# The last feed-forward block of a two-layer transformer kernel, done tile by tile

## The chip, the cores and the metric

The kernel runs on the 8 cores of one Trainium2 chip. Every core runs the same program on its own inputs, and no core talks to another. The metric is the device time in microseconds (us) of the slowest core. The kernel before takes 139.52 us, the median of 3 runs (139.46 to 139.81).

## The reference, cut to what matters

The input x is 2 sequences of 1024 tokens with 256 channels. Two pre-norm layers follow each other, each an attention and a feed-forward part:

```python
x = x + linear_attention(layernorm(x))     # 8 heads of 32, relu on q and k
x = x + gated_ffn(layernorm(x))            # per token one of two experts, 256 -> 512 -> 256, gelu or relu
x = x + channel_attention(layernorm(x))    # 16 heads, softmax over 128x128 of channels, not of tokens
x = x + ternary_ffn(layernorm(x))          # 256 -> 1024 -> 256, exact gelu, weights rounded to -1, 0, 1
```

The change is about the last line. `_L1_ffn_ref` rounds w1 (1024x256) and w2 (256x1024) to ternary values, and computes `gelu(h @ w1q.T + b1) @ w2q.T + b2`. The output is the whole x, 2x1024x256 numbers of 32 bits.

## The kernel before, in words

A core holds one sequence (1024 tokens, 8 tiles of 128 tokens) and computes all of it up to the third line. The last two lines it finishes only for its own two tiles (OWN = 2), that is 256 tokens; four cores share a sequence.

All work is cut into items such as `K.0` or `h3.1`. Four strings of items, PE_ORDER, ACT_ORDER, DVE_ORDER and POOL_ORDER (L50 to L76), are written out by hand and say in which order each engine takes its items. Engines are tied together by semaphores alone: an item waits until what it reads is there. DMAs are issued by the sync engine, in program order.

Precision: products are done with numbers split in two parts of type fp32r, `hi + lo`. ScalarE writes hi, VectorE (or GpSimd) writes lo = value - hi, and TensorE adds up the products hi*hi, hi*lo and lo*hi. The ternary weights are exact, so the last block needs hi and lo of the moving or stationary activations only.

The items that matter here, in order of their tail of PE_ORDER:

- `U.a`, `o.a`: the end of the channel attention. `o.0` and `o.1` (L909) fill one bank for each own tile, VectorE adds it to x (L867).
- `heat.n`: products of a matrix of ones with itself, whose result nobody reads, 4 with 512 moving columns each (L933). `heat.1 heat.5` are ahead of the last norm's transpositions, `heat.2` behind them.
- `S.3.t`, `N.3.t`: statistics of own tile t (VectorE L692, L697; GpSimd L489, L495) and the normalized rows (VectorE L384).
- `T.3.t`: two 128x128 transpositions (L954), ScalarE writes their hi part (L555), VectorE the lo part (L706).
- `ft.j`: an eighth of the ternary weights (VectorE L884 and L886). The last of them, `ft.7`, is behind `T.3.1` in DVE_ORDER.
- `h3.j`, j = 0 to 3: TensorE multiplies two blocks of 128 hidden units with both own tiles at once, 256 moving columns: for each block 2 products with hi and 2 with lo (L918). The first one waits for the hi parts of both tiles. ScalarE then does two gelus of 256 columns (L653), VectorE the hi part (L892), and `lg.j` the lo part (`low_gelu`, L421).
- `y3.j`: for each own tile 2 products with hi and 2 with lo of 256 moving columns (the ternary w2); all four `y3` stand behind all four `h3`. After `y3.3` VectorE adds tile 0 and tile 1 to x (L899), and the sync engine stores each tile when it is added (L453).

TensorE takes each product as two instructions: a load of the 128x128 stationary operand (PEld in the profile) and the product itself (PE). A product of two operands in plain fp32 shows as two pairs.

Of the kernel before, what the change touches and what calls it, by code (L numbers as in the profile page):

```python
# [47 lines left out]


PE_ORDER = """  # L50
heat.0 wc.wk heat.4 T.0.0 T.0.1 wc.wq T.0.2 T.0.3 K.0 K.1 q.0 ks.0 X.0 K.2 K.3 q.1 ks.1 ks.2 ks.3 X.1 X.2 X.3 q.2 OT.0
vk q.3 M OT.1 pr.0 OT.2 pr.1 OT.3 pr.2 pr.3 T.1.0 T.1.1 H.0.0 H.0.1 H.0.2 H.0.3 H.1.0 T.1.2 H.1.1 H.1.2 Y.0.0 Y.0.1
T.1.3 H.1.3 H.2.0 Y.1.0 H.2.1 H.2.2 H.2.3 fs ws Y.1.1 vt.0 H.3.0 H.3.1 Y.2.0 vt.1 H.3.2 H.3.3 Y.2.1 Y.3.0 Y.3.1 G.0
RW.0 G.1 G.2 G.3 RW.1 kb.0 kb.1 kb.2 s.0 s.1 RW.2 t.0 RW.3 t.1 U.0 U.1 o.0 o.1 heat.1 heat.5 T.3.0 T.3.1 heat.2 h3.0
h3.1 h3.2 h3.3 y3.0 y3.1 y3.2 y3.3
"""
ACT_ORDER = """
W.wk T.0.0 T.0.1 T.0.2 W.wq R.0.0 K.0 R.0.1 T.0.3 K.1 q.0 W.w0a K.2 K.3 R.0.2 R.0.3 W.w0b q.1 W.w1a W.w1b xk q.2 OT.0
q.3 M pre.gelu.0 OT.1 OT.2 OT.3 fa.0 N.1.0 N.1.1 T.1.0 T.1.1 H.0.0 H.0.1 H.0.2 N.1.2 H.0.3 H.1.0 fa.1 T.1.2 N.1.3
W.wo3 fa.2 fa.3 H.1.1 T.1.3 H.1.2 H.1.3 H.2.0 H.2.1 H.2.2 W.wo0 W.k ws H.2.3 W.wo1 H.3.0 H.3.1 vt.0 R.2.0 H.3.2 H.3.3  # L60
vt.1 N.2.1 R.2.1 N.2.2 R.2.2 N.2.3 R.2.3 evG sx W.wo2 pre.exp.1 s.0 s.1 pre.gelu.2 t.0 evR t.1 U.0 U.1 T.3.0 T.3.1
h3.0 h3.1 h3.2 h3.3
"""
# [13 lines left out]


# [26 lines left out]
def transformer(nc, x_in, wk, wq, wv, wproj, w0a, w0b, w1a, w1b, wo, qk, qq, qv, f1, f2, columns, rows, bv,
                out):
    with ExitStack() as ctx:
# [551 lines left out]
        def _(dve):  # L659
# [16 lines left out]
            for item in DVE_PLAN:  # L676
# [209 lines left out]
                    nc.vector.scalar_tensor_tensor(t, r, thr[:, i:i + 1], below, ALU.is_gt,  # L886
                                                   ALU.subtract).then_inc(f_tern, 1)
                elif kind == "h3":
                    j, = at
                    fs = slice(2 * j, 2 * j + 2)  # L890
                    dve.wait_ge(h3_act, j + 1)
                    nc.vector.tensor_copy(gh[:, fs, :], gf[:, fs, :]).then_inc(h3_hi, 1)  # L892
# [8 lines left out]

        @block.tensor
        def _(pe):
# [18 lines left out]
            for item in PE_PLAN:  # L922
# [270 lines left out]
                                                for c in range(CH) for i in range(2)]).then_inc(o_filled, 1)  # L1193
                elif kind == "h3":

                    j, = at
# [4 lines left out]
                    for f in (2 * j, 2 * j + 1):
                        fs, bank = slice(f * P, (f + 1) * P), ps[:, (2 + j) % 4, f % 2 * GO:(f % 2 + 1) * GO]
                        add(bank, [(f1t[:, c, fs], xTh[:, c, pair(0)]) for c in range(CH)], first=True)
                        if j == 0 and f == 0:
                            pe.wait_ge(xT_lo, max(turned(("T", 3, p)) for p in range(OWN)))
                        last = add(bank, [(f1t[:, c, fs], xTl[:, c, pair(0)]) for c in range(CH)], last=True)
                    last.then_inc(h3_filled, 1)
                elif kind == "y3":
# [8 lines left out]
                    for t in range(OWN):  # L1217
                        last = add(ps[:, 4 + t, 0:C], [(gl[:, f, t * P:(t + 1) * P], f2t[:, f, :]) for f in (2 * j, 2 * j + 1)],
                                   last=j == F1T // 2 - 1)
                        if j == F1T // 2 - 1:  # L1220
                            last.then_inc(y3_filled, 1)


# [63 lines left out]
```

## Time and profile before

| | us |
|---|---|
| median of 3 runs | 139.52 |
| the profiled execution, whole time | 139.47 |
| its span on the slowest core, first to last instruction | 137.7 |
| TensorE busy (a modelled figure) | 129.9 |
| VectorE busy | 104.7 |
| ScalarE busy | 78.3 |
| GpSimd busy | 69.3 |

The granted TensorE clock was 0.998 to 1.000 of full speed on all cores, and the spans of the cores lie between 136.7 and 137.7 us. Time that the profiled execution needs outside the span is 139.47 - 137.7 = 1.8 us. Of the chain of waits that ended last, 84% is TensorE, 6% the load of x at the start, 3% VectorE, 2% GpSimd and 1% ScalarE.

### The profile page before, as it was taken

What the parts mean: (1) busy time and instruction counts of PE and PEld (TensorE: products, weight loads), DVE (VectorE), ACT (ScalarE), POOL (GpSimd) and SP (SyncE); (2) the same over time, 40 slices, a digit from 0 to 9 for tenths busy, and PEclk for the clock granted to TensorE, in tenths of its full rate; (3) what the DMA queues carried; (4) which work ended last, traced back from release to release, by engine and by line L of the source; (5) the groups of instructions that cost most, each with busy time, mean ns of one, the idle gap of its engine ahead of it and who ended that gap; (6) DMA issues with size and microseconds to landing.
All of it is one profiled execution on the core that took longest, in us unless ns stands there. A gap on an engine that the chain in (4) does not pass through costs nothing.

```text
span 137.7 us, 2459 instructions; the slowest of 8 cores (136.7 to 137.7 us)
## 1 busy us (share of the span) xinstructions
PE 129.9 (94%) x827; PEld 116.2 (84%) x827; DVE 104.7 (76%) x245; ACT 78.3 (57%) x147; POOL 69.3 (50%) x86
## 2 busy tenths in 40 slices
...
GB/s 112 202 300 273 326 358 309 312 5 7 0 2 19 271 234 361 264 0 0 0 0 5 0 2 0 0 5 0 0 0 0 5 0 0 0 0 2 7 0 76
DMA packets 3037, 11.91 MB, mean 86 GB/s; under 512 B 336, under 2 KB 848, under 8 KB 2384
## 3 DMA queue, kind: packets, MB, share of 16 engines
...
q8 instruction: 7, 0.11, 0.3%
q14 instruction: 6, 0.05, 0.1%
HBM read 11.48 MB, written 0.26 MB: 85 GB/s over the span
## 4 chain that ended last, share of the span: by engine, by line
PE 84%; DMA 6%; DVE 3%; issue 2%; POOL 2%; ACT 1%; DVEq 0%; SPq 0%; ACTq 0%
PE ps L918 66%; PE ps L909 11%; DMA x<-in_x 6%; PE ps L954 3%; PE ps L996 1%; POOL rstd L495 1%; PE ps L1086 1%; PE ps L933 1%; DVE stats L692 1%; PE ps L1167 1%; DVE x L754 1%; ACT xn L381 0%; ACT xTh L555 0%; POOL vare L489 0%; DVE mv L697 0%
## 5 line engine op out<-in xcount | busy, mean ns | idle before, releaser
L489 POOL TENSOR_SCALAR vare<-mv 128x2 f32<-128x2 f32 (+1 forms) x14 | 3.5, 252 | 32.2 <-DVE mv L697 32.0
L519 POOL TENSOR_TENSOR x<-x,rowc 128x512 f32<-128x512 f32 x10 | 13.8, 1389 | 5.2 <-DVE xn L384 2.8
L595 ACT ACTIVATE hh<-ps,cols 128x512 fp32r<-128x512 f32 x16 | 11.1, 691 | 9.3 <-PE ps L918 8.7
L692 DVE BATCH_NORM_STATS2 stats<-x 128x6 f32<-128x256 f32 x26 | 9.8, 416 | 7.1 <-DMA x<-in_x 6.9
L381 ACT ACTIVATE xn<-x,shift,rstd 128x256 f32<-128x256 f32 x14 | 7.7, 603 | 8.2 <-POOL shift L501 8.2
L334 POOL TENSOR_TENSOR wo_l<-wo_raw,wo_h 128x1024 fp32r<-128x1024 f32 x3 | 7.4, 2480 | 9.4 <-ACT wo_h L532 9.4
L358 DVE TENSOR_TENSOR hl<-ps,hh 128x512 fp32r<-128x512 f32 x16 | 10.5, 684 | 1.0 <-ACT ps L596 0.7
L555 ACT ACTIVATE xTh<-ps 128x512 fp32r<-128x512 f32 (+1 forms) x10 | 5.5, 557 | 10.0 <-PE ps L954 10.0
L596 ACT ACTIVATE ps<-ps,cols 128x512 f32<-128x512 f32 x16 | 10.6, 660 | 0.0
L495 POOL TENSOR_TENSOR rstd<-vare,mhalf 128x2 f32<-128x2 f32 (+1 forms) x14 | 9.8, 701 | 0.6
L933 PE MATMUL ps<-ones 128*128 128x512 f32 x25 | 8.5, 484 | 1.3 <-DVE ones L670 1.3
L788 DVE SCALAR_TENSOR_TENSOR x<-ps,mask,x 128x256 f32<-128x256 f32 x16 | 7.0, 478 | 2.5 <-PE ps L918 2.5
L347 POOL TENSOR_TENSOR xrl<-xn,xrh 128x512 fp32r<-128x512 f32 x5 | 6.1, 1242 | 5.0 <-ACT xrh L563 5.0
L918 PE MATMUL ps<-w1b_h,hh 128*128 128x256 f32 x32 | 8.4, 295 | 0.0
L918 PE MATMUL ps<-w0b_l,hh 128*128 128x256 f32 x32 | 8.0, 283 | 0.0
L918 PE MATMUL ps<-w0b_h,hh 128*128 128x256 f32 x32 | 8.0, 282 | 0.0
L918 PE MATMUL ps<-w1b_l,hh 128*128 128x256 f32 x32 | 8.0, 282 | 0.0
L909 PE MATMUL ps<-M,O 128*128 128x256 f32 x32 | 7.5, 382 | 0.1
L933 PEld LDWEIGHTS ps<-ones 128*128 128x128 f32 x25 | 5.5, 226 | 2.4 <-DVE ones L670 1.3
L762 DVE SCALAR_TENSOR_TENSOR gated<-xn,rowc 128x256 f32<-128x256 f32 x8 | 7.4, 948 | 0.0
L384 DVE TENSOR_SCALAR xn<-x,mv,rstd 128x256 f32<-128x256 f32 x12 | 6.6, 584 | 0.9 <-POOL rstd L495 0.8
L706 DVE TENSOR_TENSOR xTl<-ps,xTh 128x512 fp32r<-128x512 f32 (+1 forms) x10 | 6.0, 630 | 1.5 <-ACT xTh L555 1.5
...
## 6 DMA issues: line engine op xcount, KB each, us to landing
...
```

Of the source, the lines that this page charges most:

```text
L334: eng.tensor_tensor(wl["wo"][:, ts, :], raw["wo"][:, ts, :], f32(wh["wo"][:, ts, :]), ALU.subtract).then_inc(w_lo[k], 1)
L358: eng.tensor_tensor(hl[u % 2][:, f, :], ps[:, 2 + i % HB, :], f32(hh[u % 2][:, f, :]), ALU.subtract).then_inc(h_lo[f], 1)
L381: last = eng.activation(xn[:, slot(k, p), i, :], x[:, t, :], ACT.Identity, bias=shift[:, n % 4, i:i + 1], scale=rstd[:, n % 4, i:i + 1])
L495: nc.gpsimd.tensor_tensor(rstd[:, n % 4, 0:w], vare[:, n % 4, 0:w], mhalf[:, 0:w], ALU.pow).then_inc(rstd_ready, 1)
L519: nc.gpsimd.tensor_tensor(xs, xs, bias.to_broadcast([P, 2, C]), ALU.add).then_inc(biased, 1)
L595: nc.scalar.activation(hh[e][:, f, :], bank, func, bias=bias)
L596: nc.scalar.activation(bank, bank, func, bias=bias).then_inc(h_act, 1)
L692: last = nc.vector.bn_stats(stats[:, n % 8, i, :], x[:, t, :])
L762: last = nc.vector.scalar_tensor_tensor(gated[:, i, :], xn[:, slot(1, p), i, :], 1.0, row["g0"], ALU.mult, ALU.mult, accum_out=logit[:, 2 ...
L909: last = mm(dst, a, b, start=(i == 0), stop=(i == len(terms) - 1))
L918: ins = mm(dst, a, b, start=first and i == 0, stop=last and i == len(terms) - 1)
L933: mm(ps[:, 1 if at[0] in (6, 7, 8) else 0, :], ones[:], ones[:].rearrange("p (a n) -> p a n", a=1).to_broadcast([P, 4, P]), start=True, st ...
```

## The change

The last block is done tile by tile: `T.3.0`, then the first half of the hidden units for tile 0, then `T.3.1`, and so on. `h3.t.j` and `y3.t.j` now have a tile t and a half j (four blocks of 128 hidden units each). A product of `h3` has 128 moving columns instead of 256, and there are 64 of them instead of 32. There are 16 gelus of 128 columns instead of 8 of 256. `y3` keeps its 32 products of 256 moving columns, and all `y3` items still stand behind all `h3` items. `heat.2` is gone. The first `h3` waits for its own tile only. The orders of all four engines are written anew, from start to end.

```diff
 PE_ORDER, the old and the new, from their starts to X.0, around M, and their ends
-heat.0 wc.wk heat.4 T.0.0 T.0.1 wc.wq T.0.2 T.0.3 K.0 K.1 q.0 ks.0 X.0
+heat.0 wc.wk heat.4 T.0.0 T.0.1 wc.wq T.0.2 K.0 K.1 T.0.3 q.0 X.0
...
-q.2 OT.0 vk q.3 M OT.1 pr.0 OT.2 pr.1 OT.3 pr.2 pr.3 T.1.0 T.1.1 H.0.0
+OT.0 OT.1 vk q.3 M OT.2 pr.0 pr.1 OT.3 pr.2 pr.3 T.1.0 T.1.1 H.0.0
...
-U.0 U.1 o.0 o.1 heat.1 heat.5 T.3.0 T.3.1 heat.2 h3.0 h3.1 h3.2 h3.3 y3.0 y3.1 y3.2 y3.3
+U.0 U.1 o.0 o.1 heat.1 heat.5 T.3.0 h3.0.0 T.3.1 h3.0.1 h3.1.0 h3.1.1 y3.0.0 y3.0.1 y3.1.0 y3.1.1
 ACT_ORDER, the end
-evG sx W.wo2 pre.exp.1 s.0 s.1 pre.gelu.2 t.0 evR t.1 U.0 U.1 T.3.0 T.3.1 h3.0 h3.1 h3.2 h3.3
+evG W.wo2 sx s.0 s.1 pre.gelu.2 t.0 t.1 evR U.0 U.1 T.3.0 T.3.1 h3.0.0 h3.0.1 h3.1.0 h3.1.1
 DVE_ORDER, from Y.3.1 on
-Y.3.1 S.2.3 ft.2 lR.2.2 lR.2.3 ft.3 ft.4 evG ft.5 lsx kb.0 kb.1 kb.2 s.0 s.1 p.0 p.1 pb.0 pb.1 ft.6
-evR wb.0 wb.1 o.0 S.3.0 o.1 S.3.1 N.3.0 N.3.1 T.3.0 T.3.1 ft.7 h3.0 lg.0 h3.1 lg.1 h3.2 h3.3 lg.2 lg.3 y3.3
+Y.3.1 S.2.3 lR.2.2 lR.2.3 ft.4 lW.wo3 ft.5 evG lsx kb.0 kb.1 kb.2 s.0 s.1 p.0 p.1 pb.0 ft.6 ft.7 evR
+pb.1 wb.0 wb.1 o.0 S.3.0 o.1 N.3.0 S.3.1 T.3.0 N.3.1 T.3.1 h3.0.0 lg.0.0 h3.0.1 lg.0.1 h3.1.0 lg.1.0 h3.1.1 lg.1.1
+y3.0 y3.1
 POOL_ORDER, the middle
-lR.0.3 B.0.3 lW.w0a.1 lW.w1b.0 lW.w0a.0 lN.1 lN.2 lN.3 S.1.0 S.1.1 lW.w1b.1
+lR.0.3 lN.1 bdiff lN.2 B.0.3 lW.w0a.1 lN.3 S.1.0 S.1.1 lW.w1b.0 lW.w0a.0 S.1.2 lW.w1b.1
...
+        def tile(t):
+            return slice(t * P, (t + 1) * P)
...
-        def low_gelu(eng, j):
-            fs = slice(2 * j, 2 * j + 2)
-            eng.wait_ge(h3_hi, j + 1)
-            eng.tensor_tensor(gl[:, fs, :], gf[:, fs, :], f32(gh[:, fs, :]), ALU.subtract).then_inc(h3_lo[j], 1)
+        def low_gelu(eng, t, j):
+            fs = slice(4 * j, 4 * j + 4)
+            eng.wait_ge(h3_hi, 2 * t + j + 1)
+            eng.tensor_tensor(gl[:, fs, tile(t)], gf[:, fs, tile(t)], f32(gh[:, fs, tile(t)]),
+                              ALU.subtract).then_inc(h3_lo[2 * t + j], 1)
...  ScalarE, the gelus
-                    for f in (2 * j, 2 * j + 1):
-                        last = nc.scalar.activation(gf[:, f, :], ps[:, (2 + j) % 4, f % 2 * GO:(f % 2 + 1) * GO], ACT.Gelu,
+                    for f in range(4 * j, 4 * j + 4):
+                        last = nc.scalar.activation(gf[:, f, tile(t)], ps[:, (2 + 2 * t + j) % 4, tile(f % 4)], ACT.Gelu,
                                                     bias=parts["fb1"][:, f:f + 1])
...  TensorE, the first product
-                    pe.wait_ge(xT_hi, max(turn(("T", 3, p)) for p in range(OWN)) + 1)
-                    for f in (2 * j, 2 * j + 1):
-                        fs, bank = slice(f * P, (f + 1) * P), ps[:, (2 + j) % 4, f % 2 * GO:(f % 2 + 1) * GO]
-                        add(bank, [(f1t[:, c, fs], xTh[:, c, pair(0)]) for c in range(CH)], first=True)
+                    pe.wait_ge(xT_hi, turn(("T", 3, t)) + 1)
+                    for f in range(4 * j, 4 * j + 4):
+                        fs, bank = tile(f), ps[:, (2 + 2 * t + j) % 4, tile(f % 4)]
+                        add(bank, [(f1t[:, c, fs], xTh[:, c, tile(t)]) for c in range(CH)], first=True)
                         if j == 0 and f == 0:
-                            pe.wait_ge(xT_lo, max(turned(("T", 3, p)) for p in range(OWN)))
-                        last = add(bank, [(f1t[:, c, fs], xTl[:, c, pair(0)]) for c in range(CH)], last=True)
+                            pe.wait_ge(xT_lo, turned(("T", 3, t)))
+                        last = add(bank, [(f1t[:, c, fs], xTl[:, c, tile(t)]) for c in range(CH)], last=True)
...  TensorE, the second product
-                    pe.wait_ge(h3_hi, j + 1)
-                    for t in range(OWN):
-                        add(ps[:, 4 + t, 0:C], [(gh[:, f, t * P:(t + 1) * P], f2t[:, f, :]) for f in (2 * j, 2 * j + 1)],
-                            first=j == 0)
-                    pe.wait_ge(h3_lo[j], 1)
+                    pe.wait_ge(h3_hi, 2 * t + j + 1)
+                    fs = range(4 * j, 4 * j + 4)
+                    add(ps[:, 4 + t, 0:C], [(gh[:, f, tile(t)], f2t[:, f, :]) for f in fs], first=j == 0)
+                    pe.wait_ge(h3_lo[2 * t + j], 1)
+                    last = add(ps[:, 4 + t, 0:C], [(gl[:, f, tile(t)], f2t[:, f, :]) for f in fs], last=j == 1)
```

## Rows read from the trace of the kernel before

**Rows 1.** The page, part 1: busy us, share of the span, instructions.

```profile
PE 129.9 (94%) x827; PEld 116.2 (84%) x827; DVE 104.7 (76%) x245; ACT 78.3 (57%) x147; POOL 69.3 (50%) x86
```

**Rows 2.** Windows: from:to and length, busy us (instructions) of each engine, clock, DMA.

```profile
38.80:45.00 6.20, 4.96 (x30) 4.08 (x27) 3.88 (x9) 4.79 (x9) 5.19 (x11) 1.00 0.10 30
45.00:80.00 35.00, 34.67 (x202) 29.68 (x203) 32.02 (x72) 26.70 (x44) 22.89 (x23) 1.00 0.36 108
80.00:118.90 38.90, 38.90 (x258) 35.48 (x256) 31.23 (x78) 18.61 (x38) 16.52 (x19) 1.00 0.00 1
```

**Rows 3.** The chain that ended last, 125.4 us on: start, length, what.

```profile
125.41 0.27 issue
126.09 0.93 PE ps L933 x4
127.02 7.48 PE ps L918 x62
134.59 0.42 DVE x L899
```

**Rows 4.** Timeline from 122 us: start, length of the group, engine, line, what.

```profile
122.31 2.20 PE L933 MATMUL ps<-ones 128*128 128x512 f32 x8
...
124.47 0.41 PE L954 MATMUL ps<-identity,xn 128*128 128x128 f32 x2
...
124.92 0.39 ACT L555 ACTIVATE xTh<-ps 128x256 fp32r<-128x256 f32 x1 [5.14 <-PE ps L954]
...
125.34 0.43 DVE L706 TENSOR_TENSOR xTl<-ps,xTh 128x256 fp32r<-128x256 f32 x1
...
126.86 0.40 PE L918 MATMUL ps<-xTh,f1t 128*128 128x256 f32 x2
...
134.08 0.64 PE L918 MATMUL ps<-f2t,gl 128*128 128x256 f32 x4
...
135.05 0.82 SPq L453 DMA_DIRECT2D out<-x  x2
```

**Rows 5.** Timeline, weight loads alone (PEld), at 45, 72 and 125 us.

```profile
44.97 0.30 PEld L918 LDWEIGHTS ps<-xTh,w0a_h 128*128 128x128 f32 x2 [0.99 <-issue]
...
72.17 0.19 PEld L1091 LDWEIGHTS ps<-asum,onesf 128*128 128x128 f32 x1
72.28 0.30 PEld L1086 LDWEIGHTS ps<-scratch,onesf 128*128 128x128 f32 x2
...
125.65 0.20 PEld L954 LDWEIGHTS ps<-identity,xn 128*128 128x128 f32 x2 [1.01 <-issue]
```

**Rows 6.** Timeline, products of 128 moving columns at 117 us, plain fp32.

```profile
117.19 1.95 PE L909 MATMUL ps<-PT,WvT 128*128 128x128 f32 x16
```

**Rows 7.** Timeline: gelus and an exp; then groups by line: busy us, mean ns.

```profile
128.04 3.72 ACT L653 ACTIVATE gf<-ps,cols 128x256 f32<-128x256 f32 x8 [1.53 <-PE ps L918]
...
112.25 0.39 ACT L633 ACTIVATE S<-S,smax 128x128 f32<-128x128 f32 x1
...
L596 ACT ACTIVATE ps<-ps,cols 128x512 f32<-128x512 f32 x16 | 10.6, 660 | 0.0
...
L421 DVE TENSOR_TENSOR gl<-gf,gh 128x512 fp32r<-128x512 f32 x4 | 2.7, 688 | 0.1
L892 DVE CAST gh<-gf 128x512 fp32r<-128x512 f32 x4 | 1.7, 424 | 1.1 <-ACT gf L653 1.1
```

**Rows 8.** Timeline, what the new orders move: 60, 90, 103, 106 and 118 us.

```profile
59.85 2.50 POOL L393 TENSOR_TENSOR scratch<-wo_raw 128x1024 f32<-128x1024 f32 x1 [0.68 <-ACT scratch L647]
...
90.55 1.57 DVE L886 SCALAR_TENSOR_TENSOR f1t<-f1raw,thr,scratch 128x512 fp32r<-128x512 f32 x1
...
102.91 0.75 DVE L886 SCALAR_TENSOR_TENSOR f2t<-f2raw,thr,scratch 128x512 fp32r<-128x512 f32 x1
...
106.21 0.61 PE L918 MATMUL ps<-k_h,Gl 128*128 128x512 f32 x2
...
118.28 0.60 ACT L624 ACTIVATE UT<-ps 128x512 f32<-128x512 f32 x1 [0.51 <-PE ps L909]
```

More of the change, by code:

```diff
@@ L50 @@
 PE_ORDER = """
[L51 to L55, printed above, removed]
+heat.0 wc.wk heat.4 T.0.0 T.0.1 wc.wq T.0.2 K.0 K.1 T.0.3 q.0 X.0 K.2 K.3 q.1 ks.0 ks.1 ks.2 ks.3 X.1 q.2 X.2 X.3 OT.0
@@ L56 @@
+OT.1 vk q.3 M OT.2 pr.0 pr.1 OT.3 pr.2 pr.3 T.1.0 T.1.1 H.0.0 H.0.1 H.0.2 H.0.3 H.1.0 T.1.2 Y.0.0 H.1.1 H.1.2 T.1.3
+Y.0.1 H.1.3 H.2.0 H.2.1 H.2.2 Y.1.0 H.2.3 ws H.3.0 fs Y.1.1 H.3.1 H.3.2 Y.2.0 H.3.3 vt.0 vt.1 Y.2.1 Y.3.0 Y.3.1 RW.0
+G.0 G.1 G.2 G.3 RW.1 kb.0 kb.1 kb.2 s.0 s.1 RW.2 t.0 RW.3 t.1 U.0 U.1 o.0 o.1 heat.1 heat.5 T.3.0 h3.0.0 T.3.1 h3.0.1
+h3.1.0 h3.1.1 y3.0.0 y3.0.1 y3.1.0 y3.1.1
 """
 ACT_ORDER = """
-W.wk T.0.0 T.0.1 T.0.2 W.wq R.0.0 K.0 R.0.1 T.0.3 K.1 q.0 W.w0a K.2 K.3 R.0.2 R.0.3 W.w0b q.1 W.w1a W.w1b xk q.2 OT.0
@@ L59 @@
[L59 to L62, printed above, removed]
+W.wk T.0.0 T.0.1 T.0.2 W.wq R.0.0 K.0 T.0.3 R.0.1 K.1 q.0 W.w0a K.2 K.3 R.0.2 R.0.3 q.1 q.2 W.w0b W.w1a xk fa.0 W.w1b
+OT.0 q.3 M OT.1 fa.1 OT.2 OT.3 N.1.0 N.1.1 T.1.0 T.1.1 pre.gelu.0 H.0.0 N.1.2 H.0.1 H.0.2 H.0.3 N.1.3 W.wo3 W.wo0
@@ L63 @@
+T.1.2 H.1.0 H.1.1 fa.2 fa.3 T.1.3 H.1.2 W.k H.1.3 H.2.0 H.2.1 ws H.2.2 H.2.3 H.3.0 W.wo1 H.3.1 H.3.2 pre.exp.1 H.3.3
+vt.0 vt.1 N.2.1 R.2.0 R.2.1 N.2.2 R.2.2 N.2.3 R.2.3 evG W.wo2 sx s.0 s.1 pre.gelu.2 t.0 t.1 evR U.0 U.1 T.3.0 T.3.1
+h3.0.0 h3.0.1 h3.1.0 h3.1.1
 """
 DVE_ORDER = """
-S.0.0 lW.wk T.0.0 T.0.1 N.0.0 S.0.1 S.0.2 lW.wq N.0.1 lR.0.0 K.0 S.0.3 T.0.2 T.0.3 K.1 N.0.2 N.0.3 K.2 K.3 lD.0 nd.0
-lD.1 lN.0 nd.1 xk lD.2 vk nd.2 M lD.3 nd.3 pr.0 S.1.0 pr.1 S.1.1 pr.2 pr.3 T.1.0 T.1.1 S.1.2 S.1.3 lW.w0b.0 lW.w1a.1
@@ L67 @@
-lH.0.0 lH.0.1 mk.0 lH.0.2 lH.0.3 mb.0 mk.1 Y.0.0 mb.1 lH.1.0 T.1.2 T.1.3 lH.1.1 lH.1.2 lH.1.3 mk.2 mb.2 Y.0.1 lH.2.0
-lH.2.1 Y.1.0 lH.2.2 S.2.0 fs ft.0 Y.1.1 lH.2.3 S.2.1 mk.3 N.2.0 lH.3.0 lH.3.1 Y.2.0 lW.wo3 lH.3.2 lH.3.3 mb.3 Y.2.1
-ft.1 Y.3.0 S.2.2 Y.3.1 S.2.3 ft.2 lR.2.2 lR.2.3 ft.3 ft.4 evG ft.5 lsx kb.0 kb.1 kb.2 s.0 s.1 p.0 p.1 pb.0 pb.1 ft.6
-evR wb.0 wb.1 o.0 S.3.0 o.1 S.3.1 N.3.0 N.3.1 T.3.0 T.3.1 ft.7 h3.0 lg.0 h3.1 lg.1 h3.2 h3.3 lg.2 lg.3 y3.3
+S.0.0 lW.wk T.0.0 N.0.0 T.0.1 S.0.1 lW.wq lR.0.0 T.0.2 N.0.1 K.0 S.0.2 S.0.3 K.1 T.0.3 N.0.2 N.0.3 K.2 K.3 lD.0 lD.1
@@ new lines @@
+nd.0 nd.1 lN.0 lD.2 lW.w0b.0 xk nd.2 vk lW.w1a.1 M lD.3 nd.3 pr.0 S.1.0 pr.1 S.1.1 pr.2 S.1.2 T.1.0 T.1.1 pr.3 S.1.3
+lH.0.0 mk.0 lH.0.1 lH.0.2 lH.0.3 mb.0 Y.0.0 T.1.2 mk.1 mb.1 lH.1.0 T.1.3 lH.1.1 lH.1.2 mk.2 lH.1.3 lH.2.0 mb.2 Y.0.1
+Y.1.0 S.2.0 lH.2.1 lH.2.2 fs lH.2.3 ft.0 ft.1 lH.3.0 Y.1.1 S.2.1 mk.3 Y.2.0 lH.3.1 mb.3 lH.3.2 lH.3.3 N.2.0 ft.2 Y.2.1
+Y.3.0 S.2.2 ft.3 Y.3.1 S.2.3 lR.2.2 lR.2.3 ft.4 lW.wo3 ft.5 evG lsx kb.0 kb.1 kb.2 s.0 s.1 p.0 p.1 pb.0 ft.6 ft.7 evR
+pb.1 wb.0 wb.1 o.0 S.3.0 o.1 N.3.0 S.3.1 T.3.0 N.3.1 T.3.1 h3.0.0 lg.0.0 h3.0.1 lg.0.1 h3.1.0 lg.1.0 h3.1.1 lg.1.1
@@ L71 @@
+y3.0 y3.1
 """
 POOL_ORDER = """
-S.0.0 S.0.1 B.0.1 S.0.2 S.0.3 B.0.2 B.0.0 lR.0.1 lR.0.2 lR.0.3 B.0.3 lW.w0a.1 lW.w1b.0 lW.w0a.0 lN.1 lN.2 lN.3 S.1.0
-S.1.1 lW.w1b.1 lW.w0b.1 lW.w1a.0 S.1.2 bdiff B.1.0 B.1.1 S.1.3 B.1.3 B.1.2 wf lW.wo0 S.2.0 S.2.1 lW.k.1 lW.k.0 lR.2.1
-lR.2.0 B.2.0 S.2.2 S.2.3 lW.wo1 lW.wo2 S.3.0 S.3.1 B.3.0
+S.0.0 S.0.1 lR.0.1 S.0.2 S.0.3 B.0.1 B.0.2 B.0.0 lR.0.2 lR.0.3 lN.1 bdiff lN.2 B.0.3 lW.w0a.1 lN.3 S.1.0 S.1.1
+lW.w1b.0 lW.w0a.0 S.1.2 lW.w1b.1 lW.w0b.1 lW.w1a.0 S.1.3 B.1.0 B.1.1 B.1.3 B.1.2 wf lW.wo0 lW.k.1 lW.k.0 lW.wo1 S.2.0
@@ L76 @@
+S.2.1 lR.2.1 lR.2.0 S.2.2 B.2.0 S.2.3 lW.wo2 S.3.0 S.3.1 B.3.0
 """
@@ L888, in _ @@
                 elif kind == "h3":
[L889 to L892, printed above, removed]
+                    t, j = at
+                    fs = slice(4 * j, 4 * j + 4)
+                    dve.wait_ge(h3_act, 2 * t + j + 1)
+                    nc.vector.tensor_copy(gh[:, fs, tile(t)], gf[:, fs, tile(t)]).then_inc(h3_hi, 1)
                 elif kind == "lg":
                     low_gelu(dve, *at)
-                elif kind == "y3" and at[0] == F1T // 2 - 1:
+                elif kind == "y3":
+                    t, = at
                     dve.wait_ge(biased, biases(3, 0))
-                    for t in range(OWN):
-                        dve.wait_ge(y3_filled, t + 1)
-                        nc.vector.tensor_tensor(x[:, t, :], ps[:, 4 + t, 0:C], x[:, t, :], ALU.add).then_inc(y3_added, 1)
+                    dve.wait_ge(y3_filled, t + 1)
+                    nc.vector.tensor_tensor(x[:, t, :], ps[:, 4 + t, 0:C], x[:, t, :], ALU.add).then_inc(y3_added, 1)
         @block.tensor
@@ L1194, in _ @@
                 elif kind == "h3":
-                    j, = at
+                    t, j = at
                     pe.wait_ge(f_tern, FT)
```

13 lines of the change are left out of this document (5 added, 8 removed).

## The prediction, made before the changed kernel was run

> **What bounds the kernel now.** I read the page first, then busy time by windows, then the chain of waits, then the timeline of the end. On the page TensorE is busy 94% of the span and no other engine above 76% [rows 1]. The windows say where it isn't busy: 0.33 us are free between 45 and 80 us and none between 80 and 118.9 us; between 38.8 and 45 us, where the second norm needs its statistics, 1.24 us are free [rows 2]. So until 119 us new orders can win little, since the same products must be done, and they can lose where an engine comes late. The chain of the end goes through the last tile's norm, its transposition, four heat products, and then 7.48 us of L918 without a gap, up to the add at 134.59 [rows 3]. The end is TensorE's too: what lengthens its queue from 124.5 us on lengthens the kernel, less what starts earlier.
>
> **How a product is priced.** The 64 products of h3 and y3 now run from 126.86 [rows 4] to the last start, 134.08 + 3 x 0.12 = 134.44: 0.12 us each, at 256 columns. The change gives h3 128 columns. The trace has no fp32r product that narrow, so I bound it. Below: half of 0.12, or the distance of the two loads of a transposition, 0.20 - 0.14 = 0.06 us (0.14 is one load) [rows 5]. Above: 0.12, as now. Which end is nearer depends on the weight load, which every product has in front of it. At 72 us there are products of 4 moving columns, which cost nothing by themselves: their loads start at 72.17, 72.28 and 72.28 + 0.30 - 0.19 = 72.39, thus 0.11 apart. The loads of L918 at 44.97, fp32r with nothing ahead of them, are 0.30 - 0.19 = 0.11 apart too [rows 5]. The 16 instructions of 128 columns at 117 us come every (1.95 - 0.27)/15 = 0.112 us [rows 6], though in plain fp32, where moving may bound as well. I take 0.112 us for h3, bound by the load: half the columns save next to nothing.
>
> The Trainium skill, "TensorE: Matmul & The Clock Gate", section "LDWEIGHTS (loading the stationary operand)", puts a load at its column count over 1.2, an estimate of 107 ns here; the section on weight-path modes says that the fast load brings nothing for fp32. By the first figure h3 would cost 64 x 0.107 = 6.8 us. But its section "Back-to-back issue gap" speaks the other way, with 81 ns for a sustained stream of load and product at 128 columns; by it h3 would cost 5.2 us, an estimate, and it is the middle of the first rival below. The loads 0.11 apart under 4-column products speak for the former.
>
> **The change, part by part.** Times are those of the profiled execution.
>
> 1. Start of h3. Now 126.86: it waits for both tiles and for heat.2. New: T.3.0 stays at 124.47, since N.3.0 is ready sooner, but the eight heats run until 122.31 + 8 x 0.26 = 124.4. Its hi part is there at 124.92 + 0.39 = 125.31 [rows 4]. With 0.2 us until TensorE resumes (0.27 in the chain [rows 3]) h3.0.0 starts at 125.5. Gain 1.36 us; heat.2's four products are in it, 0.27 of it is what they delay now.
> 2. The lo part of tile 0 is ready at 125.34 + 0.43 = 125.77 [rows 4]. Two products fill 0.22 us, the third would start at 125.73 and starts at about 125.95. Loss 0.2.
> 3. T.3.1 now stands between products: 2 x 0.11 = 0.24 with its load. Its rows are ready by 126.2, before TensorE comes to it at 127.5. Loss 0.24.
> 4. h3: 64 x 0.112 = 7.17 against 32 x 0.12 = 3.84. Loss 3.33.
> 5. y3: 32 products of 256 columns, 3.84 us, as now. Nothing.
>
> Sum: -1.36 + 0.2 + 0.24 + 3.33 = +2.4 us; the last product starts at 136.84 instead of 134.44.
>
> What must stay hidden beside it. A gelu of 256 columns comes every (3.72 - 0.47)/7 = 0.464 us, one of 512 takes 0.66 [rows 7]: a slope of 0.19 per 256 columns gives 0.38 at 128. (Bounds: 0.28 by the slope of plain copies, 0.39 for 256 columns [rows 4] and 0.60 for 512 [rows 8]; 0.464 if columns didn't count; the exp of 128 took 0.39, near my value [rows 7].) Four gelus are 1.52 us, and a group of h3 takes 16 x 0.112 = 1.8 us, so ScalarE keeps up. In its order T.3.1 is ahead of the first gelus, so these start at 128.3 and not at 127.5. The last group is filled at 133.3, its gelus end at 134.9, hi and lo (0.42 + 0.69 [rows 7]) at 136.1. TensorE reaches the first product with the last lo at 133.1 + 28 x 0.12 = 136.46. Cover 0.3 us. With gelus of 0.464 the lo comes at 136.95 instead, and the end 0.5 us later.
>
> The last add: now tile 1's waits until tile 0's is done and ends at 135.35, 0.91 behind the last product's start. New, tile 0 is long added: 0.28 drain + 0.09 + 0.42 = 0.79. Gain 0.12. The two stores' issues (0.82 together now [rows 4]) part, and the last keeps its distance to the add.
>
> 6. evR is put behind t.1 on ScalarE. U.0 is filled at 118.25 and its copy starts at 118.28 [rows 8]; new, evR (0.60) ends at about 118.4. o.0 and the heats move by 0.12, and with them T.3.0 by 0.1, its heats being the later of two conditions. ft.7 goes ahead of evR on VectorE, 1.25 us; the adds of wb then end at 120.8, just before o.0's bank at 121.04. Hidden, but 0.2 from not being so. Taken: +0.1.
> 7. The body. Up to pr.1 TensorE does the same set of items as now, so the add of pair 1, and behind it norm, T.1.1 and H.0.0 at 45.0, stay: the 1.24 us free there stay free. The rest I followed item by item through the timeline: pre.gelu.0 goes into ScalarE's gap ahead of H.0.0's gelu; lW.w0a.0 ends on GpSimd about 0.7 before the product that reads it; wo's fold, three adds of 2.50 and one of 1.35 behind the last fa at about 61.7, ends at 70.6 [rows 8], and ws comes at 71.3. The nearest to a new stall is evG: VectorE has ft.4, lW.wo3 and ft.5 ahead of it, ending at 104.75, or later when GpSimd reads beside it, as at 90.55, where the same operation took 1.57 instead of 0.75 [rows 8]. Gl is then ready at 105.7 to 107, and TensorE reads it at 106.21. I take 0 for the body; its bounds are -0.6 (half of what the windows leave free, as the norm's chain can't vanish) and +1.2.
>
> Sum: 139.47 + 2.4 - 0.12 + 0.1 = 141.85. The median of the runs is 0.05 above the profiled execution; I forecast 141.8.
>
> **The rivals.**
> A. The narrow products are as fast as their columns (0.06), and ScalarE becomes the bound. h3.0.0 then ends at 126.8, T.3.1's copy at 127.6, and 16 gelus of 0.38 last until 133.7; hi, lo and the four last products bring the last start to about 135.3. Change about +0.6: 140.1 us. For it: transpositions load at 0.06. Against it: fp32r loads 0.11 apart.
> B. The other side: the same speed of products with gelus of 0.28, the plain copies' slope. Then TensorE stays the bound: h3 ends at 129.9, the last lo is there at 133.35, and y3's last start is at 133.7, 0.7 earlier than now; with the add 0.8 is won: 138.7 us. The sign turns where 129.5 + 16 g = 134.4, at a gelu of g = 0.31. Against it speak both the loads and the exp's 0.39.
> C. A new wait in the body, in front of kb.0 at Gl: up to 1.2 on top of the forecast: 143.0 us. It decides from the point where ft.5 ends later than 105.3.
> D. The new orders win back the body's free time, nearly 2 us in all with the stall before pr.0, while the tail costs 2.3: 139.8 us. Against it: the same chain leads to H.0.0.
> That TensorE's clock falls when heat.2 is gone: it is idle for 0.8 us at 124.7, and there are gaps of the same size at 43 to 45 us, at a granted clock of 1.00 [rows 2]. I give it no case of its own.
>
> **How the numbers follow.** Forecast 76%, with its own range of 141.2 to 142.6 (pitch 0.107 to 0.12: -0.3 to +0.5; slow gelus +0.5; body +-0.3). A 5%, B 5%, C 8%, D 4%, and 2% for a larger gain in the body. 0.3% of 139.5 is 0.42 us, about what a measurement tells from no change. Slower: the forecast, C and most of A, 87%. Same: D and the rest of A, 6%. Faster: B and the last case, 7%. The range, 140.6 to 143.0, holds the forecast and most of C, and leaves out A, B and D.
>
> **What would show it.** In the trace after, h3's 16 products of a group should span 1.7 to 1.9 us, its loads lie 0.11 apart, and the first h3 product start near 125.5. y3 should follow h3 without a gap, and the last product start about 2.4 us later than now. The gelus should take 0.35 to 0.42 us. H.0.0 should start within 0.3 of 45.0, and o.0 within 0.3 of 119.0. The forecast is wrong if a group takes about 1 us, or if o.0 starts more than 1 us from where it is.

## The result, and the profile after

The changed kernel takes 141.55 us, the median of 4 runs (140.89 to 143.69), beside 139.49 us for the kernel before (4 runs, 139.40 to 139.81). The ratio is 1.0128, with a 95% interval of 1.0087 to 1.0168: slower, by 1.8 us as the ratio has it and by 2.06 us between the medians. Six more runs gave 141.63, ratio 1.013 (1.0091 to 1.0168). The medians of the cores' spans are 137.40 us before and 138.90 after. The profiled execution took 140.89 us, the lowest of its runs. Ratios and intervals, here and below, leave out slow runs (here that of 143.69, with one core at a lower clock), medians and ranges don't, and in the last four experiments below every core's clock was reduced for part of the program, before's too, so those are compared only with the runs of before beside them.

Page of the kernel after, the span and part 1 (columns as in [rows 1]):

```profile
span 139.2 us, 2526 instructions; the slowest of 8 cores (138.3 to 139.2 us)
...
PE 132.6 (95%) x855; PEld 119.9 (86%) x855; DVE 105.8 (76%) x245; ACT 78.5 (56%) x155; POOL 69.3 (50%) x86
```

TensorE works 2.7 us more than in [rows 1], its loads 3.7 us more; ScalarE has 8 more instructions and 0.2 us more work. The rest stands in the timeline of the end, core 4 (start, length of the group, engine, line, what; L924 is the old L918, L960 the old L954):

```profile
118.52 3.68 PE L915 MATMUL ps<-Rf,UT 128*128 128x256 f32 x16
...
123.89 0.38 PE L960 MATMUL ps<-identity,xn 128*128 128x128 f32 x2
...
124.31 0.38 ACT L561 ACTIVATE xTh<-ps 128x256 fp32r<-128x256 f32 x1 [5.00 <-PE ps L960]
124.73 0.42 DVE L712 TENSOR_TENSOR xTl<-ps,xTh 128x256 fp32r<-128x256 f32 x1 [1.07 <-ACT xTh L561]
...
124.84 0.41 PE L924 MATMUL ps<-xTh,f1t 128*128 128x128 f32 x2 [0.56 <-ACT xTh L561]
...
125.21 0.44 PE L924 MATMUL ps<-xTl,f1t 128*128 128x128 f32 x2
...
125.64 0.30 PEld L924 LDWEIGHTS ps<-xTl,f1t 128*128 128x128 f32 x2
...
125.87 0.30 PEld L924 LDWEIGHTS ps<-xTh,f1t 128*128 128x128 f32 x2
...
127.24 0.38 PE L924 MATMUL ps<-xTl,f1t 128*128 128x128 f32 x2
...
132.15 0.39 PE L924 MATMUL ps<-xTl,f1t 128*128 128x128 f32 x2
...
132.38 0.69 PE L924 MATMUL ps<-f2t,gh 128*128 128x256 f32 x4
...
132.58 1.14 ACT L659 ACTIVATE gf<-ps,cols 128x128 f32<-128x128 f32 x4 [0.65 <-PE ps L924]
...
134.22 0.69 DVE L426 TENSOR_TENSOR gl<-gf,gh 128x512 fp32r<-128x512 f32 x1
...
135.78 0.64 PE L924 MATMUL ps<-f2t,gl 128*128 128x256 f32 x4
136.53 0.42 DVE L905 TENSOR_TENSOR x<-ps,x 128x256 f32<-128x256 f32 x1 [1.29 <-PE ps L924]
```

A pair of h3's products now comes every 0.22 us, and so does a pair of their loads, which lasts 0.30: with 0.19 for one load the two loads of a pair lie 0.11 apart, as in [rows 5]. From the pair at 127.24 to that at 132.15 there are 22 pairs in 4.91 us, 0.1116 us for one product of 128 columns. One of 256 costs 0.12. h3 and y3 together last from 124.84 to 135.78 + 3 x 0.12 = 136.14, 11.30 us, against 7.58 in [rows 4].

Waits of TensorE after (line waited for, us in all, times, longest):

```profile
PE ps L924 <- ACT xTh L561: 1.3, 2, 0.8
PE ps L939 <- DVE ones L676: 1.3, 1, 1.3
PE ps L924 <- DVE hl L363: 0.7, 1, 0.7
PE ps L960 <- ACT xn L386: 0.5, 1, 0.5
```

The wait for hl is new, and of the two for xTh the shorter one, 0.56, is the new start of h3; the others the kernel had before as well. VectorE and GpSimd around it, after, in two timelines of one core:

```profile
62.90 2.60 DVE L768 SCALAR_TENSOR_TENSOR gated<-xn,rowc 128x256 f32<-128x256 f32 x1
...
65.54 2.23 DVE L773 TENSOR_SCALAR mask<-logit 128x2 f32<-128x2 f32 x1
67.81 0.17 DVE L774 TENSOR_SCALAR mask<-mask 128x2 f32<-128x2 f32 x1
67.89 1.29 DVE L363 TENSOR_TENSOR hl<-ps,hh 128x512 fp32r<-128x512 f32 x2
```

```profile
62.75 4.99 POOL L401 TENSOR_TENSOR scratch<-scratch,wo_raw 128x1024 f32<-128x1024 f32 x2
```

The new order puts mk.2 (L768 to L774, the gate's logits and masks of two tiles) ahead of lH.1.3 (L363, a lo part of the gated feed-forward's hidden units), and it meets GpSimd's fold of wo. The two adds of L401 end at 65.21 (62.75 + 2.46, the first alone) and 67.74. The second L768, an operation that took 0.42 us before, at 55.66 with GpSimd idle, takes 2.60 and ends at 65.50, and an operation on 128x2 elements, 0.17 us elsewhere, ends at 67.77. Twice VectorE's instruction is stretched and ends just behind GpSimd's. The lo part is then ready at 67.89 + 0.69 = 68.58 and TensorE resumes at 68.64. The Trainium skill, "SBUF — State Buffer", section "SBUF: two separate sides", says that the two engines share one pair of ports, for VectorE's instructions in a 2-port mode or with two inputs in SBUF, and that whichever starts first keeps it for its whole instruction; these ends agree.

### The profile page after: what moved, and what is told of

Its sections match the earlier page's. It is cut to its first block, busy times and chain, and to the rows that moved or that the text cites. A ratio compares the mean times of both kernels' runs of the same rounds, so it can differ in the third digit from the quotient of the medians.

```text
span 139.2 us, 2526 instructions; the slowest of 8 cores (138.3 to 139.2 us)
## 1 busy us (share of the span) xinstructions
PE 132.6 (95%) x855; PEld 119.9 (86%) x855; DVE 105.8 (76%) x245; ACT 78.5 (56%) x155; POOL 69.3 (50%) x86
## 4 chain that ended last, share of the span: by engine, by line
PE 75%; ACT 10%; DVE 8%; issue 4%; POOL 1%; ACTq 0%; DVEq 0%; POOLq 0%
PE ps L924 52%; PE ps L915 12%; PE ps L939 5%; PE ps L960 3%; DVE gated L768 2%; ACT xn L386 2%; ACT ps L602 2%; ACT hh L601 2%; DVE mask L773 2%; ACT xTh L561 1%; DVE hl L363 1%; ACT wo_h L538 1%; PE ps L1002 1%; DVE x L760 1%; ACT scratch L653 1%
## 5 line engine op out<-in xcount | busy, mean ns | idle before, releaser
L363 DVE TENSOR_TENSOR hl<-ps,hh 128x512 fp32r<-128x512 f32 x16 | 10.5, 683 | 1.1 <-ACT ps L602 1.0
L939 PE MATMUL ps<-ones 128*128 128x512 f32 x21 | 7.3, 497 | 1.3 <-DVE ones L676 1.3
L924 PE MATMUL ps<-w0b_h,hh 128*128 128x256 f32 x32 | 8.2, 290 | 0.0
L924 PE MATMUL ps<-w1b_h,hh 128*128 128x256 f32 x32 | 8.1, 286 | 0.0
L924 PE MATMUL ps<-w1b_l,hh 128*128 128x256 f32 x32 | 8.0, 283 | 0.0
L924 PE MATMUL ps<-w0b_l,hh 128*128 128x256 f32 x32 | 8.0, 282 | 0.0
L784 DVE SCALAR_TENSOR_TENSOR x<-rowc,mask,x 128x256 f32<-128x256 f32 x8 | 7.7, 998 | 0.1
L939 PEld LDWEIGHTS ps<-ones 128*128 128x128 f32 x21 | 4.8, 234 | 2.4 <-DVE ones L676 1.3
L915 PEld LDWEIGHTS ps<-M,O 128*128 128x128 f32 x32 | 5.9, 190 | 1.0 <-DVE M L740 0.3
```

The costliest lines, as they stand in the source:

```text
L363: eng.tensor_tensor(hl[u % 2][:, f, :], ps[:, 2 + i % HB, :], f32(hh[u % 2][:, f, :]), ALU.subtract).then_inc(h_lo[f], 1)
L784: last = nc.vector.scalar_tensor_tensor(x[:, t, :], row["b0b"], mask[:, t, 0:1], x[:, t, :], ALU.mult, ALU.add)
L915: last = mm(dst, a, b, start=(i == 0), stop=(i == len(terms) - 1))
L924: ins = mm(dst, a, b, start=first and i == 0, stop=last and i == len(terms) - 1)
L939: mm(ps[:, 1 if at[0] in (6, 7, 8) else 0, :], ones[:], ones[:].rearrange("p (a n) -> p a n", a=1).to_broadcast([P, 4, P]), start=True, st ...
```

## The experiments

Two orders stand at the centre, the one up to o.0 (the body) and the one behind it (the tail). The theory: the tail costs all of the loss, through the load in front of each narrow product, and the body gives a few tenths back.

**The same kernel once more.**

> The changed kernel as it is, timed beside the parts below on one chip. In the two traces the end from the first transposition of the last norm on costs 2.2 us (last product 17.62 us after o.0's first product, against 15.46), and the work ahead of it is 0.5 us shorter (o.0's first product, median of the eight cores: 118.28 against 118.77). Theory, both hold: 1.5 to 2.0 us slower than before, about 141.2. Rival, the body's gain was luck of the profiled execution: 2.1 to 2.4 us slower, about 141.7.

141.63 us (140.97 to 144.23), 1.94 above before's 139.69 beside it (22 runs). The size holds. It lies in the theory's range, but only 0.16 below the rival's, and doesn't decide between them by itself; o.0 starts at 118.38 in the median of this trace's cores, again earlier than before.

**The tail alone**: the code of after and its order of the tail, with before's order up to it.

```diff
 ... kb.0 kb.1 kb.2 ... U.0 U.1 o.0 o.1 heat.1 heat.5      (as before)
-T.3.0 T.3.1 heat.2 h3.0 ...
+T.3.0 h3.0.0 T.3.1 h3.0.1 ...                             (as after)
```

> The new end (tile by tile, 128 columns, 16 gelus, no heat.2) behind the old orders of all engines. Theory, 64 narrow products at 0.111 us instead of 32 at 0.12 are the cost: 2.1 to 2.4 us slower than before, about 141.7, and o.0 where it was before (118.8). Rival, the cost comes from the new orders: within 0.5 us of before.

141.68 us (6 runs, 141.35 to 153.8; in that of 153.8 two cores were granted 0.88), ratio 1.0137 (1.0101 to 1.0173). The cores' median is 139.40, 2.0 above before, and o.0 starts at 118.72, where it was. The rival is out: the tail alone costs what the whole change costs, a little less than the 2.1 to 2.4 of the theory.

**The body alone**: before's code with after's orders up to o.0, and heat.2 and h3 by whole tiles of 256 columns behind.

> The new orders of all engines up to o.0, with the old end (256 columns, 8 gelus, heat.2). Theory: the body gains what o.0's start shows, 0.3 to 0.6 us faster than before, about 139.0. Rival, the gain was luck: the same as before, 139.5. If it is slower, the timed runs pay for waits that the profiled execution didn't show.

139.40 us (12 runs, 139.22 to 140.31), ratio 0.998 (0.996 to 1.000); cores 137.10, 0.3 less than before, and o.0 at 118.46. By the whole time the gain is 0.29 us, at the low end of the theory, with an interval that reaches no change. The parts add up within 0.2: +2.0 and -0.3 for the cores' median, against +1.5 for both (+1.6 in the six runs beside them).

**64 moving columns in h3**: half of the last block's activations are left out.

```diff
-add(bank, [(f1t[:, c, fs], xTh[:, c, tile(t)]) for c in range(CH)], first=True)
+add(bank, [(f1t[:, c, fs], xTh[:, c, half]) for c in range(CH)], first=True)
```

> The changed kernel with 64 instead of 128 moving columns in each of the 64 products of h3; half of the activations of the last block is left out. Theory, a product costs its weight load (0.111 us) whatever it moves: h3's loads stay 0.111 us apart, and the time is that of the changed kernel within 0.3 us. Rival, moving sets part of the price: at 64 columns the distance falls to 0.06 to 0.08 us, and the kernel is 2 to 3 us faster.

147.77 us (147.27 to 148.62), ratio 1.0619 (1.0587 to 1.0651), some 6 us above what was expected. The loads alone, core 4:

```profile
125.71 0.30 PEld L924 LDWEIGHTS ps<-xTl,f1t 128*128 128x128 f32 x2
125.93 0.30 PEld L924 LDWEIGHTS ps<-xTh,f1t 128*128 128x128 f32 x2
...
128.84 0.55 PEld L924 LDWEIGHTS ps<-xTh,f1t 128*128 128x128 f32 x2
129.27 0.55 PEld L924 LDWEIGHTS ps<-xTl,f1t 128*128 128x128 f32 x2
```

Windows of the same core (from:to and length, busy us of PE, PEld, DVE, ACT, POOL, the granted clock, DMA):

```profile
126.00:128.00 2.00, 2.00 (x21) 2.00 (x20) 0.26 (x1) 0.67 (x3) 1.08 (x1) 1.00 0.01 4
128.00:130.00 2.00, 2.00 (x15) 2.00 (x14) 1.29 (x3) 1.61 (x7) 0.00 (x0) 0.69 0.03 8
130.00:132.00 2.00, 2.00 (x11) 2.00 (x11) 1.12 (x2) 0.27 (x2) 0.00 (x0) 0.50 0.00 0
```

Two things are read here. While the clock is 1.00 (2.4 GHz), half the columns change nothing: a pair of loads every 0.22 us, as with 128. That is the theory's claim, and the rival's 0.06 to 0.08 is out. Then the granted clock falls to 0.50 (1.2 GHz), though TensorE's record is busy 2.00 of 2.00 us, and pairs come every 0.43. All 32 of 32 core executions have a mean clock of 0.965 or less. This fall is the miss of the expectation, which said nothing of the clock; why it comes with 64 columns and not with 128 isn't shown.

The slow stretch also bears on products of 256 columns. The loads of core 1 around the end of h3, granted 0.50 all the while:

```profile
136.32 0.55 PEld L924 LDWEIGHTS ps<-xTh,f1t 128*128 128x128 f32 x2
136.74 0.55 PEld L924 LDWEIGHTS ps<-xTl,f1t 128*128 128x128 f32 x2
137.17 0.97 PEld L924 LDWEIGHTS ps<-f2t,gh 128*128 128x128 f32 x4
138.03 0.97 PEld L924 LDWEIGHTS ps<-f2t,gl 128*128 128x128 f32 x4
138.88 0.97 PEld L924 LDWEIGHTS ps<-f2t,gh 128*128 128x128 f32 x4
```

Two products of 64 columns take 0.42 to 0.43 us, four of y3's, with 256 columns, 0.85 to 0.86: 0.214 us for one of either width. So at half clock a product of 256 columns costs no more than its load; whether moving 256 columns takes as long by itself isn't parted. At full clock 256 columns cost 0.12 instead of 0.1116; where these 0.008 us come from isn't shown.

**Without heat.2**: the body alone, minus the four heat products.

```diff
-... heat.5 T.3.0 T.3.1 heat.2 h3.0 ...
+... heat.5 T.3.0 T.3.1 h3.0 ...
```

> As the one before, without the four heat products between T.3.1 and the first h3. Theory: they hold the first h3 back by 0.25 us (its inputs are ready at 126.52, it starts at 126.86), so 0.15 to 0.3 us faster than with them, about 138.8. Rival, they keep the clock up: without them the granted clock falls in the end, and 64 products at half the clock would cost several us.

140.62 us (11 runs, 140.23 to 141.43), ratio 1.0058 (1.0032 to 1.0085): 1.2 slower than with them. Windows of core 2, whose span is 138.9 us:

```profile
124.00:126.00 2.00, 1.00 (x5) 0.40 (x4) 0.77 (x2) 0.57 (x2) 1.32 (x3) 1.00 0.03 8
126.00:128.00 2.00, 1.66 (x9) 1.59 (x10) 0.42 (x1) 0.20 (x1) 0.52 (x1) 0.73 0.00 0
128.00:130.00 2.00, 2.00 (x11) 2.00 (x11) 0.88 (x2) 0.92 (x3) 0.00 (x0) 0.50 0.00 0
130.00:132.00 2.00, 2.00 (x17) 2.00 (x17) 1.36 (x3) 1.60 (x4) 0.00 (x0) 0.91 0.00 0
```

The clock falls to half for about 3 us, after 2 us in which TensorE was busy for 1.00. Core 3 of the same execution, at 1.00 throughout, has a span of 136.8. A mean clock of 0.988 or less was seen in 16 of 88 core executions, in 10 of 11 runs on at least one core; with heat.2 in 0 of 96. Where the clock holds, the cores' median is 136.95, 0.15 faster as the theory said; where it falls it is 138.80. A program ends with its slowest core, so a fall on 18% of the cores is paid nearly every time. The fall may not be all of it: the one run without any took 140.23, still 0.8 above 139.40.

**heat.2 in the changed kernel**, between T.3.0 and h3.0.0.

> The changed kernel with heat.2 (four products of 512 columns, 1.04 us) in the gap between T.3.0 and h3.0.0, which is 0.8 us. Theory: it only fills the gap, 0.1 to 0.4 us slower than the changed kernel (h3 starts later by what sticks out), and no core falls to half clock, where 2 of 80 did without it. Rival, the gap costs clock more often than the traces show: the median falls below that of the changed kernel, 141.2 or less.

141.26 us (141.05 to 143.76), ratio 1.0117 (1.0098 to 1.0136). h3.0.0 follows T.3.0 by 1.15 us (124.31 to 125.46) instead of 0.95; the interval doesn't part it from after, so neither theory nor rival is borne out. The clock fell in 1 of 40 core executions (the theory had none), without heat.2 in 2 of 80. So a fall of the clock is not what makes after slower than before: in the other 78 the clock holds, and the median of all 80 is still 1.5 above before's. Why it is rarer here than in the 16 of 88 above isn't shown; what differs in the trace is the gap ahead of h3, 0.95 us from T.3.0 to h3.0.0.

**mk.2 behind lH.1.3**, on the body alone, to remove the new wait for hl, and the same with one heat product less.

```diff
-... T.1.3 lH.1.1 lH.1.2 mk.2 lH.1.3 lH.2.0 mb.2 ...
+... T.1.3 lH.1.1 lH.1.2 lH.1.3 mk.2 lH.2.0 mb.2 ...
```

> The new orders with the old end and heat.2 (139.40 us in the run before this), and on VectorE mk.2 behind lH.1.3 instead of ahead of it. In the trace of the changed kernel a product at 68.6 us waits 0.65 us for lH.1.3, which stands behind mk.2: 5.4 us of mask and gate operations on SBUF, slow while GpSimd folds wo. Theory: that wait goes, 0.3 to 0.7 us faster, about 138.9. Rival, mk.2 then holds up lH.2.0 and Y.0.1 and the wait comes back at H.3.0: the same as 139.40.

> As the one before, with three products in heat.2 and in nothing else fewer. Theory: the first h3 is held back 0.2 us less, 0.1 to 0.2 us faster, as long as the clock holds. Rival, the clock needs the fourth: some cores fall to half clock in the last 8 us, as 16 of 88 did without heat.2, and the median of the slowest core rises by up to 1 us.

141.63 us (ratio 1.016, 1.0134 to 1.0187) and 141.47 (1.0132, 1.0116 to 1.0148). The gain didn't come, a larger wait did. The second, with one heat product less, is 0.16 us below the first, within the noise, and its clock fell on 1 of 32 core executions. TensorE's timeline and waits of the first, core 0:

```profile
74.71 0.36 PE L918 MATMUL ps<-w1b_h,hh 128*128 128x256 f32 x1 [1.14 <-DVE x L788]
```

```profile
PE ps L918 <- DVE x L788: 2.0, 2, 1.1
```

VectorE's mb.2 (L778) in this run, then in the body alone, core 0 of each:

```profile
70.18 3.47 DVE L778 SCALAR_TENSOR_TENSOR x<-rowc,mask,x 128x256 f32<-128x256 f32 x2
```

```profile
68.85 3.02 DVE L778 SCALAR_TENSOR_TENSOR x<-rowc,mask,x 128x256 f32<-128x256 f32 x2
```

lH.1.3 now waits for ScalarE at 64.18, mk.2 starts behind it, in the middle of the fold, and ends at 69.63 instead of 67.74. mb.2 then runs beside GpSimd's split of wo (L334, 69.55 to 71.94) and of k. Its two operations took 3.47 us, where the kernel before takes 0.88, at 69.53, with GpSimd idle. The adds that free the bank of H.2 (L788) start at 73.69 instead of 71.91, and TensorE stands 2.0 us for them, where the body alone waits 0.7 for hl.

**mk.2 later still, and GpSimd's splits later.** orders_mask_split puts mk.2 behind Y.0.1 and mb.2 ahead of lH.2.3; orders_fold_then_pause also puts GpSimd's S.2.0 ahead of lW.wo0, S.2.1 behind it, and lW.wo1 later.

> The new orders with the old end and heat.2. On VectorE lH.1.3, lH.2.0 and Y.0.1 go ahead of mk.2, and mb.2 behind lH.2.2, S.2.0 and fs, so that neither a lo part nor a bank's release stands behind an SBUF operation that GpSimd slows. Theory, the waits for VectorE at 68 to 74 us are what keeps the new orders from their gain: both waits go, 0.5 to 1.0 us faster than the new orders with the old end (139.40), about 138.7. Rival, the wait comes back a third time (lH.2.1 behind mk.2): 139.4 or more.

> As the one before, and on GpSimd the splits of wk and of wo1 are put behind the statistics of the third norm again, as in the kernel before, so that GpSimd reads SBUF less while VectorE does mb.2. Theory: mb.2 costs 0.9 instead of about 3 us where GpSimd pauses, 0 to 0.3 us faster than the one before. Rival, GpSimd is then late for the lo rows of the third norm (xrl) or for wo1: a wait of TensorE at 92 to 104 us, 0.3 to 2 us slower.

145.41 us (11 runs) and 147.92 (6 runs) beside 145.60 for before. The first only looks like a draw: on cores 0 to 3, at the same mean clock as before (0.98), it takes 140.5 to 141.1 us against 139.0 to 139.2. It has waits of 0.9 for L788 and 0.7 for hl. The second takes 142.6 to 143.8 there. It is 2.5 above the first, more than its rival's 0.3 to 2, with waits of 2.0 for hl and, on three of these four cores, 1.6 for Gl. Neither removes the wait; each moves it to another consumer.

**mk.2 earlier**, ahead of mb.1, before GpSimd starts its fold; run twice, on two chips.

```diff
-... Y.0.0 T.1.2 mk.1 mb.1 lH.1.0 T.1.3 lH.1.1 lH.1.2 mk.2 lH.1.3 ...
+... Y.0.0 T.1.2 mk.1 mk.2 mb.1 lH.1.0 T.1.3 lH.1.1 lH.1.2 lH.1.3 ...
```

> The new orders with the old end and heat.2 (139.40 us), and on VectorE mk.2 ahead of mb.1, at about 58 us, where its rows are ready and GpSimd stands still, instead of behind lH.1.2, where GpSimd's fold of wo slows it from 1.2 to 5.4 us. Theory: the product at 68 us no longer waits for lH.1.3 (0.65 us on most cores, 1.3 on some), nothing else moves, 0.5 to 0.9 us faster, about 138.7, and faster than the kernel before by 0.6 to 1.0. Rival, T.1.3's lo part or lH.1.0, 1.2 us later than now, holds up H.2.0 at 62 us: 139.4 or more.

> The kernel of the run before this (new orders, old end, heat.2, mk.2 ahead of mb.1), on another chip: on the last one every core ran its first microseconds at a reduced clock, and the kernel before took 145.07 us there, this one 143.9. Theory: the difference of about 1 us holds where the clock is full, 138.4 to 138.9 us beside 139.6. Rival: it was the noise of that chip, 139.4.

On the first chip 143.90 us beside before's 145.07, on the second 141.77 beside 141.28, so the second expectation missed: slower by 0.5. It was also wrong on the first chip's clock, which cores 0 to 3 of the trace were granted in full up to 9 us and at 0.91 from 9 to 40. The waits for hl and L788 are gone in both traces: all four operations of mk.2 now last 0.17 to 0.42 us. Medians by core on the first chip: cores 2 and 3, at before's clock, take 1.1 and 1.2 us less, cores 4 to 7 1.0 to 1.6 less at clocks lower by 0.01, cores 0 and 1, at 0.96 instead of 0.98, the same and 0.7 more. On the second: cores 0 to 5 take 136.6 to 138.0 us, before 138.1 to 139.3, so 1.0 to 1.6 less, at mean clocks that differ by at most 0.006; cores 6 and 7 take 139.6 and 139.7 against 139.1 and 139.2, at 0.96 instead of 0.98. Windows of the second chip's trace, core 0, then core 6 (columns as above):

```profile
60.00:80.00 20.00, 20.00 (x120) 17.57 (x119) 16.04 (x32) 12.45 (x22) 14.19 (x8) 0.99 0.00 1
```

```profile
60.00:80.00 20.00, 20.00 (x117) 17.86 (x116) 14.12 (x33) 11.00 (x20) 13.38 (x7) 0.88 0.01 2
```

Core 6 once more, in steps of 2 us:

```profile
70.00:72.00 2.00, 2.00 (x17) 2.00 (x16) 1.71 (x3) 0.00 (x0) 1.86 (x2) 0.81 0.00 0
74.00:76.00 2.00, 2.00 (x9) 1.30 (x8) 1.46 (x5) 0.77 (x2) 1.57 (x2) 1.00 0.00 0
```

Core 6 was granted 0.88 over these 20 us, and its span, 139.6 us, is 1.9 to 2.7 longer than those of cores 0 to 3. In steps of 2 us the 0.88 is 0.81 from 60 to 72 us and 1.00 from 74 on; core 7 has the same. 0.81 is neither the 0.50 of the falls above nor full. So the order is worth a microsecond or more on a core whose clock is that of before, and two cores pay it back. Why cores 6 and 7 are cut in that stretch, and what the order is worth at the full clock of the main runs, stays open; a kernel that beats the one before is therefore not shown.

## Why the prediction was right, and where its steps missed

The forecast was 141.8 us and slower at 87%; measured 141.55, inside both ranges. By its steps, in the profiled executions:

- **How a product is priced, step 4.** Held, and it carries the result: 0.1116 instead of 0.112. The whole of h3 and y3 grew by 11.30 - 7.58 = 3.72 (steps 2 to 5 said 3.77), and h3_64_columns shows the load as the bound. The figure of the Trainium skill's page "TensorE: Matmul & The Clock Gate", section "Back-to-back issue gap", 81 ns at 128 columns, doesn't hold for these fp32r products, which took 0.1116 us. The prediction calls it the middle of rival A, but A's own price was 0.06. One reading behind the step was loose. Of the loads at 72.17, 72.28 and 72.39 only the first is of a product of 4 columns; the other two belong to L1086, whose products have 512:

```profile
72.17 0.28 PE L1091 MATMUL ps<-asum,onesf 128*128 128x4 f32 x2
72.31 1.11 PE L1086 MATMUL ps<-scratch,onesf 128*128 128x512 f32 x2
```

  The load at 72.28 does come 0.11 behind that of the second product of 4 columns; the last of the three says nothing of narrow products.
- **Steps 1 to 3.** T.3.0 to h3 is 0.95 us, 2.39 before: a gain of 1.44 where 1.36 was said. The lo part and T.3.1 cost 7.54 - 64 x 0.1116 = 0.40 together, said 0.44.
- **The last add.** It ends at 136.95, 0.81 behind the last product's start (said 0.79).
- **Step 6 missed.** No delay from evR: o.0 comes 1.79 us behind the start of U, as before (118.98 - 117.19), and T.3.0 5.37 behind o.0 instead of 5.49. It was -0.1 and not +0.1. The start of o.0 before:

```profile
118.98 3.68 PE L909 MATMUL ps<-Rf,UT 128*128 128x256 f32 x16
```

- **Step 7 missed.** The body isn't worth 0. o.0 starts at 118.28 in the median of the cores and not 118.77, 0.49 earlier; the body alone makes the cores 0.3 faster. The prediction followed the items one by one and found no new wait. It didn't add up the old ones that go: 0.24 at 53.99 (for lH.0.2), 0.43 at 63.46 (lH.1.0) and 0.16 at 64.61 (T.1.3), 0.83 in all, of which hl's new wait takes 0.65. The rest came at the second norm, H.0.0 starting at 44.77 and not 45.00. That makes 0.41 of the 0.46 by which the two profiled cores differ at o.0 (118.98 and 118.52). And the new wait stood elsewhere than rival C put it. Gl was ready at 104.7, a microsecond before its read; the price of VectorE beside GpSimd, seen in [rows 8], was applied to ft.5 alone and not to mk.2. Two of the old waits in the timeline before (two products of 512 columns start 0.23 apart, so the next were due at 53.75 and 63.03):

```profile
53.29 0.62 PE L918 MATMUL ps<-xTl,w1a_h 128*128 128x512 f32 x2
53.99 0.70 PE L918 MATMUL ps<-xTh,w1a_h 128*128 128x512 f32 x2
...
62.57 0.63 PE L918 MATMUL ps<-xTl,w1a_h 128*128 128x512 f32 x2
63.46 0.70 PE L918 MATMUL ps<-xTh,w0a_h 128*128 128x512 f32 x2 [0.26 <-issue]
```

- **Gelus of 128 columns.** Sized wrong: four in 1.14 us with one at 0.369 are (1.14 - 0.37)/3 = 0.257 apart, below the lower bound of 0.28. It cost nothing: the last lo is there at 134.91 for a read at 135.78, cover 0.87 instead of 0.3. Rival B's condition on the gelu (under 0.31) was thus met; B fell by its other one, the speed of the products.
- **heat.2's clock got no case.** Here little hung on it (a fall on 2 of 80 core executions), but orders_no_heat2 shows the risk real in the neighbouring program. The argument from gaps at 43 to 45 us didn't carry over.

The sum: -0.46 up to o.0, +2.16 from o.0 to the last product, -0.10 at the add make 1.60; the span grew by 1.5 and the profiled time by 1.42. The medians differ by 2.06. Of the 0.6 between, 0.3 is the slowest core being further from the median core in the timed runs (139.70 and 138.90 without the run of 143.69, before 137.90 and 137.40), and 0.1 is that run, without which the median is 141.43; where the rest lies isn't shown. So the nearness of 141.8 to 141.55 is in part luck: the step that carries the loss was right, but the profiled time was forecast at 141.85 and came at 140.89. The misses of steps 6 and 7 made it smaller, by 0.2 and 0.5, and the spread of the runs made the median larger again.
